# Scan on one core: the order of TensorE's work between the state's read-out and the next decays

### Which function is being tuned?

```python
delta = jax.nn.softplus(x @ W_delta + b_delta)
Bm = x @ W_B + b_B
Cm = x @ W_C + b_C
A = -jnp.exp(A_log)
dA = jnp.exp(delta[..., None] * A)
dBx = delta[..., None] * Bm[:, :, None, :] * x[..., None]

def step(h, inputs):
    dA_t, dBx_t, C_t = inputs
    h = dA_t * h + dBx_t
    y_t = jnp.einsum('bdn,bn->bd', h, C_t)
    return (h, y_t)
```

### What does the change do?

At even quarter steps (m = 0 and m = 2) TensorE makes the first of the two quads right behind the injection and ahead of the state's read-out, and the second behind the read-out; before, both stood behind it. Odd quarter steps keep their order. No instruction is added or removed, the quads go to the same PSUM banks in the same order, and each keeps its waits.

```diff
--- before.py
+++ after.py
@@ -1267,23 +1267,31 @@
                 if k == 27:
                     inject(0, 2)
                     grow(0, 3)
+            def next_quads(t, m, part):
+
+                for b, k in quads_made(t, m)[part] if t < L else []:
+                    if k == 0:
+                        pe.wait_ge(delta_loaded[b % 2], 16 * (b // 2 + 1))
+                    make_quad(b, k)
+
+            first, rest, all_of = slice(0, 1), slice(1, None), slice(0, None)
             for t in range(L + 1):
                 for m in range(GROUPS):
-                    if 1 <= t < L and m % 2 == 0:
-                        inject(t, m)
-                    if 1 <= t < L and m % 2 == 1:
-                        grow(t, m)
-                    if t >= 1 and m == 0:
-                        read_state(t - 1, 1)
-                    if t < L and m == 2:
-                        read_state(t, 0)
-                    if t < L and m == 3 and t % 2 == 1:
-                        turn_y(t // 2)
-                    if t < L:
-                        for b, k in quads_made(t, m):
-                            if k == 0:
-                                pe.wait_ge(delta_loaded[b % 2], 16 * (b // 2 + 1))
-                            make_quad(b, k)
+                    if m % 2 == 0:
+                        if 1 <= t < L:
+                            inject(t, m)
+                        next_quads(t, m, first)
+                        if t >= 1 and m == 0:
+                            read_state(t - 1, 1)
+                        if t < L and m == 2:
+                            read_state(t, 0)
+                        next_quads(t, m, rest)
+                    else:
+                        if 1 <= t < L:
+                            grow(t, m)
+                        if t < L and m == 3 and t % 2 == 1:
+                            turn_y(t // 2)
+                        next_quads(t, m, all_of)
             turn_y(NYB - 1)
```

### What does the profiler show before the change?

How to read it: one execution, slowest core, us unless ns; L and a number is a source line. 1 busy time by engine, 2 the same in 40 slices (tenths; PEclk the granted TensorE clock), 3 DMA queues, 4 the chain that set the end, 5 groups by cost and what they waited for, 6 DMA issues and landing times.

```text
span 1090.7 us, 17569 instructions
## 1 busy us (share of the span) xinstructions
PE 914.4 (84%) x5861; PEld 582.3 (53%) x5862; DVE 661.5 (61%) x1104; ACT 496.7 (46%) x945; POOL 266.9 (24%) x357
## 2 busy tenths in 40 slices
PE   8997577777777776798999999899999985479996
PEld 6773443333333331446777777667676663346664
DVE  1533877888889989754554544387777774113332
ACT  1225667788788875343222222344444432323332
POOL 4922701222221221000000000163454400602222
PEclk9998858899999899999999999999999996579999
DMA  6272579454212213841311220000000002422220
GB/s 239 98 265 108 190 228 286 124 143 105 51 37 54 55 32 129 364 175 47 91 45 45 59 74 1 0 2 2 2 1 0 1 2 116 174 68 86 83 85 26
DMA packets 96401, 100.65 MB, mean 92 GB/s; under 512 B 64334, under 2 KB 81615, under 8 KB 94672
## 3 DMA queue, kind: packets, MB, share of 16 engines
q1 hardware_dynamic: 93600, 92.50, 27.0%
q0 software_dynamic: 2736, 7.30, 1.8%
HBM read 73.10 MB, written 39.18 MB: 103 GB/s over the span
## 4 chain that ended last, share of the span: by engine, by line
PE 67%; ACT 9%; issue 9%; DVE 8%; DMA 4%; SPq 2%; another core or an unknown queue 0%; POOL 0%; ACTq 0%; DVEq 0%; POOLq 0%
PE ps L559 9%; PE ps L621 8%; PE ps L1237 6%; PE ps L1528 5%; PE ps L1118 5%; PE ps L1544 4%; PE ps L1197 3%; PE ps L1440 3%; ACT mem L1669 3%; PE ps L1374 3%; PE ps L1204 2%; PE ps L1248 2%; ACT mem L1694 2%; PE ps L1396 2%; PE ps L1386 1%
## 5 line engine op out<-in xcount | busy, mean ns | idle before, releaser
L1669 ACT ACTIVATE mem<-ps 128x512 f32<-128x512 f32 x288 | 156.4, 617 | 57.8 <-PE ps L1197 41.9
L1075 POOL TENSOR_TENSOR mem<-mem 128x296 f32<-128x296 f32 x128 | 86.8, 712 | 347.2 <-ACT mem L1764 306.9
L1052 POOL TENSOR_SCALAR mem<-mem,sm 128x16 f32<-128x16 f32 x148 | 78.6, 554 | 223.2 <-PE ps L1237 223.2
L1237 PE MATMUL ps<-mem 128*32 128x512 f32 x592 | 87.3, 661 | 36.7 <-ACT mem L1694 20.7
L559 PE MATMUL ps<-mem 128*128 (+1 forms) x384 | 110.2, 416 | 0.6 <-DVE mem L532 0.6
L1197 PEld LDWEIGHTS ps<-mem 64*128 64x128 bf16 x1140 | 53.9, 101 | 93.8 <-ACT mem L1669 74.8
L621 PE MATMUL ps<-mem 128*128 128x296 f32 x352 | 99.9, 413 | 2.5 <-DVE mem L685 2.5
L2033 DVE TENSOR_TENSOR ps<-mem 128x1024 f32<-128x1024 f32 x72 | 88.7, 1231 | 21.4 <-ACT mem L1694 20.3
L2028 DVE TENSOR_TENSOR mem<-mem 128x1024 f32<-128x1024 f32 x72 | 88.0, 1223 | 18.4 <-ACT mem L1669 18.4
L645 ACT ACTIVATE mem<-ps 128x296 f32<-128x296 f32 x88 | 36.7, 417 | 135.2 <-PE ps L559 130.8
L1197 PE MATMUL ps<-mem 64*128 64x128 bf16 x1140 | 83.8, 234 | 13.8 <-ACT mem L1669 13.7
(11 more groups left out here) (234 smaller groups left out, 1574.2 us busy)
## 6 DMA issues: line engine op xcount, KB each, us to landing
mem<-gates SPq DMA_DIRECT2D x7, 1184.0 KB, 6.1
mem<-in_w SPq DMA_DIRECT2D x2, 4096.0 KB, 16.5
slots<-mem SPq DMA_DIRECT2D x1, 6682.0 KB, 24.0
mem<-slots SPq DMA_DIRECT2D x26, 257.0 KB, 2.6
mem<-in_patches SPq DMA_DIRECT2D x7, 864.0 KB, 4.6
mem<-factor_rows SPq DMA_DIRECT2D x296, 16.0 KB, 1.8
mem<-factor_rows SPq DMA_DIRECT2D x37, 128.0 KB, 2.3
mem<-delta_rows SPq DMA_DIRECT2D x9, 512.0 KB, 4.5
```

The lines of the kernel that those rows point to most:

```text
L1075: last = nc.gpsimd.tensor_tensor(kbd[p % 2][:, a, im, :, :], bc(kT[cj][:, a, t0:t0 + L], 1, 8), bc(mask, 2, L), ALU.mult)
L1237: mm = nc.tensor.matmul(ps[32 * j:32 * j + 32, Y_BANK, :], c_win[:, win:win + 32], state(t, quad // 2)[:, quad % 2 * 512:quad % 2 * 512 + ...
L1669: nc.scalar.activation(decay_slots[b % 2][:, :, 4 * k:4 * k + 4], ps[:, ring_bank(at_), :].rearrange("p (e t) -> p t e", e=4), ACT.Exp).th ...
```

### How long did it take before?

| | before |
|---|---|
| median of 3 runs | 1093.1 us (1090.71 to 1093.35) |
| profiled execution, time | 1092.56 us |
| its span | 1090.7 us |
| PE busy | 914.4 us (84%) |
| DVE busy | 661.5 us (61%) |
| ACT busy | 496.7 us (46%) |
| stretch 190 to 440 us (in the scan), DVE L2033 + L2028 + L2044 | 78.8 + 78.3 + 77.8 us |
| same stretch, ACT L1669 + L1694 | 126.6 + 66.0 us |

### What did the forecast say?

The prediction took VectorE, nearly full in the scan and idle only where ScalarE is late, as the bound. Taking 8 us from copy waits and 4 us from block waits, together 12 us, gave 1081 us, range 1074 to 1090 us.

### Did it help?

Change in run time: -1.5%.

The changed kernel took 1078.15 us (median of four, 1075.15 to 1081.12), the kernel before 1093.22 us beside it: a ratio of 0.985 with a 95% interval of 0.9816 to 0.9884, so 15.1 us or 1.5% faster. The profiled execution after took 1076.95 us, its span is 1075.1 us; both profiled executions have a mean granted clock of TensorE of 0.92 to 0.93 over the whole program.

The account below looks back on a forecast made before the run.

Parts of the forecast that it names:

- The copy waits: VectorE's scan waits for ScalarE's copy of a grown group: 10.9 us in 250 us, of which 8 us go.
- The block waits: VectorE's eight scan waits for a block's last exponentials: about 1.5 of 2.08 us remains each, 4 us saved in all.
- the sum: VectorE's scan waits saved: 8 us for copies plus 4 us at block ends, together 12 us, to 1081 us.
- The risk named: Behind a quad awaiting its bank, read-out and next injection slip 0.4 to 0.8 us each second step, possibly to 1098 us.

### Why was the prediction right, and in what it was off?

The forecast was 1081 us, faster, by 12 us; measured 15.1 us (1093.2 to 1078.2 us; ratio 0.985, interval 0.9816 to 0.9884), and 0.9835 (0.9804 to 0.9867) when the kernel was timed again.

**The cause.** VectorE sets the pace of the scan (busy 27.7 of 30.37 us in a block of four steps before, at full clock) and waits only where ScalarE is late. ScalarE was late because in most half steps it stood, 0.64 us on average, for a quad, that is, for the four matmuls of TensorE from which one exponential makes decays. TensorE made it only behind the state's read-out of 1.06 us, and that read-out in turn began only behind ScalarE's copy of the group of the state that TensorE had grown. TensorE's wait ahead of the read-out, 190 to 430 us, before:

```profile
PE ps L1237 <- ACT mem L1694: 18.0, 22, 1.2
```

With one quad ahead of the read-out this wait is gone from the list, ScalarE's wait for quads fell from 36.9 to 11.2 us in 240 us of the scan, and a block of four steps from 30.37 to 28.89 us at full TensorE clock, and from 31.36 to 29.46 us on average at 0.94 to 0.95. That the read-out's place between the copy and the quads is what costs was shown by splitting the read-out, a quarter ahead of both quads and the rest behind them: nothing was moved ahead of TensorE's wait, ScalarE's wait for quads fell to 1.8 us, and a block took 28.87 us at full clock.

**The copy waits.** Of the 10.9 us that VectorE waited for ScalarE's copies I took 8 us away; they fell to 2.7 us, by 8.2. That it came so close is luck. These waits hang on the clock, which I had not said: in another execution of the same kernel, with the clock at 0.89 in the scan, 9.8 us of them remained. At equal clock, taken together with the small late starts told of below, they fell by 0.9 us a block at full clock, 1.3 us at 0.94 to 0.95 and 1.0 us at 0.89, which is 6 to 9 us in seven blocks.

**The block waits.** At each block's first step VectorE waits for all decays of that block. I said that most of this stays, 1.5 of 2.08 us, as ScalarE's copy and two exponentials must follow a block's last seed (VectorE's product into PSUM, from which a group is grown). Measured were 1.48 to 1.49 us at all eight block ends, 11.9 us instead of 16.7, so 4.8 us less where the sum had 4, having rounded 0.58 us a wait to 0.5. The quads of m = 2, in the second half of a step, do this nearly alone: with the order changed only there the block waits were 12.6 us, and with it changed only at m = 0 they were 16.7 us, as before.

**What the sum left out.** Over seven blocks, from the first to the last block start behind 189 us, the scan took 221.5 us before and 205.6 after, 15.9 us less. Counted from the start times of VectorE's 168 operations, against the usual 1.135 us from start to start, the block ends cost 15.1 us before and 10.9 after, the copy waits 12.4 and 3.3, and late starts too small to be listed as waits 3.3 and 0.8. So the listed waits stand for 13.3 of the 15.9 us, and 2.6 us came from small late starts that the table of waits does not hold. The first of these terms are a little over the listed idle times because an operation that waited also loses its 0.1 us overlap with the one before. I summed listed waits alone, and came out 3 us short.

**The clock's part.** The profiled pair does not compare at equal clock in the scan. The seven blocks before had 0.89 in three, 0.95 in three and 1.00 in one; the seven after had 0.94 in six and 1.00 in one. With one block at 30.37 us and six at 31.36 us, the seven before would take 218.5 us, an estimate from their own blocks, 12.9 us more than after. With all seven at 0.89 the difference is 11.4 us (226.5 us, estimated from the three such blocks before, and 215.15 us measured after). So at equal clock the change is worth 11 to 13 us of these seven blocks, and about 3 of the 15.9 us go with the clock. Whether the change itself raised the clock in the scan stays open.

**The risk named.** The forecast's strongest way to slower was that a quad which waits for its bank until ScalarE has copied y would hold up the read-out and the next injection by 0.4 to 0.8 us in each second step. With one quad ahead the quads waited for that copy 14 times between 190 and 430 us, 0.2 us each. With both quads ahead of the read-out the hold-up came, and took the whole gain: TensorE's quads waited 35.7 us for their banks in 220 us of the scan (6.3 us before), 1.03 us at the place looked at, and the time was 1095.8 us against 1095.1 (ratio 1.0019, 0.9997 to 1.004). I had expected 1076 to 1083 us for that kernel, having given TensorE slack behind the read-out that it does not have. The change works because it moves just the quad whose bank is free, or free within 0.2 us.

**What is not the change's.** In the profiled pair the part ahead of the scan was 4.4 us shorter and the part behind it 5.5 us longer than before. Behind the scan, the clock was at 0.52 in the 7 us of the hand-over and at 0.54 in 17 us at the attention's start, where before it was at 1.00 and 0.80:

```profile
448.32:455.32 7.00, 5.35 (x20) 3.50 (x21) 6.27 (x14) 0.70 (x1) 0.00 (x0) 1.00 0.99 418
703.00:720.00 17.00, 14.22 (x85) 8.18 (x85) 9.35 (x19) 6.34 (x12) 10.87 (x16) 0.80 0.00 1
```

```profile
428.13:435.13 7.00, 5.71 (x12) 4.06 (x13) 4.72 (x10) 0.00 (x0) 0.00 (x0) 0.52 1.09 461
686.05:703.05 17.00, 14.76 (x55) 8.04 (x56) 6.71 (x11) 5.61 (x9) 10.87 (x16) 0.54 0.00 1
```

In another execution of the changed kernel the hand-over had 0.71 and the attention's start 0.52. The first therefore varies between executions of one kernel. For the second I have the same low clock in both, and whether it belongs to the change stays open; with the order changed at m = 2 alone it was 0.52 as well, and there all that follows the scan's last sum took 647.9 us, as before the change (647.6). In the other execution of the changed kernel it took 649.2 us, not 653.1. The 4.4 us ahead of the scan come without any change of code too: in that other execution the scan's first copy started at 151.08 us, as before the change (151.07), and not at 146.63. What makes that part vary was not traced.

### What carries over to other kernels?

If an engine that feeds the pace-setting one waits for a product, look at what stands ahead of that product in the producer's program order: a 1.06 us read-out that the pace-setting engine is not waiting for can be moved behind a 0.4 us quad that somebody is. Move only as much as needs no resource that the consumer frees later: the second quad, whose bank came free only with the consumer's next step, cost all that the first had brought. And compare such a scan block by block at equal granted clock: of the same changed kernel, one execution's scan was 16.7 us shorter than before and another's 6.1 us, while at equal clock the mean block lost 1.5 to 1.9 us in both.

### What did the runs show of the hardware?

The granted clock can keep step with a loop. In one execution of the changed kernel six blocks in a row took 30.70 to 30.72 us at 0.89, with the lower level in the same place behind each block start, while in another the blocks took 28.89 to 29.64 us at 0.94 to 1.00. The kernel with the read-out cut to a quarter kept step too, its seven blocks 30.71 to 30.72 us each, with two low stretches of 6 to 7 us in each of the two blocks looked at. Which of the two, the loop or the clock, follows the other is not shown. The executions of the changed kernel ranged from 1072.87 to 1088.11 us. The two readings of the clock in steady stretches were 0.50 and 1.00 only; the Trainium skill, "TensorE: Matmul & The Clock Gate", section "What's actually happening", says that the gate has just these two rates and that the number of slow matmuls varies from run to run, and the traces agree with 0.50 and 1.00 and with 28.89 against 30.71 us for the same block.

Less work on TensorE went with a lower clock: with three quarters of the read-out left out its busy time in a block fell from 22.6 us (at full clock, before) to 21.5 us, but the granted clock fell to 0.77 or 0.78 in every block and a block took 30.72 us, more than the 28.89 us that the changed kernel, with all the work, took at full clock. Over the whole program the clock was 0.85 to 0.88 in all eight executions of that kernel and 0.91 to 0.93 in the 25 of the kernel before beside it.
